# Segment softmax of a graph layer: a running maximum with decaying sums, and its arguments made by TensorE

**Profile.** How to read it: one execution, slowest core, us unless ns; L and a number is a source line. 1 busy time by engine, 2 the same in 40 slices (tenths; PEclk the granted TensorE clock), 3 DMA queues, 4 the chain that set the end, 5 groups by cost and what they waited for, 6 DMA issues and landing times. The chain is left out here.

```text
span 1392.4 us, 23066 instructions
## 1 busy us (share of the span) xinstructions
PE 981.5 (70%) x6779; PEld 797.5 (57%) x6779; DVE 1144.0 (82%) x1292; ACT 858.9 (62%) x2161; POOL 992.3 (71%) x1052
## 2 busy tenths in 40 slices
PE   1766766677111223558999999999997888988871
PEld 1655656555001112446777777777775667777761
DVE  4999999688999997966888888888885688888870
ACT  2888888455068887745666666666664455555530
POOL 4777777677876777777777767777776077777775
PEclk9999999899555555668999999999998899999985
DMA  5888888997894114673656666677665455545420
GB/s 131 263 288 285 279 283 271 284 237 217 339 408 151 52 52 134 197 236 99 204 197 207 205 200 225 218 234 243 229 232 187 133 154 168 170 149 177 153 65 16
DMA packets 148047, 277.57 MB, mean 199 GB/s; under 512 B 51448, under 2 KB 81502, under 8 KB 147870
## 3 DMA queue, kind: packets, MB, share of 16 engines
q1 hardware_dynamic: 113278, 227.11, 48.3%
q0 software_dynamic: 34720, 49.90, 13.1%
HBM read 156.48 MB, written 121.97 MB: 200 GB/s over the span
## 5 line engine op out<-in xcount | busy, mean ns | idle before, releaser
L852 PEld LDWEIGHTS psum<-w_sb,yb 128*128 128x128 f32 x2352 | 279.5, 195 | 78.5 <-issue 70.2
L852 PE MATMUL psum<-w_sb,yb 128*128 128x64 f32 x2352 | 292.1, 278 | 18.7 <-DVE x1b L1467 15.6
L455 POOL DMA_INDIRECT out_dram<-reg_m,put_idx x196 | 195.3, 997 | 107.9 <-issue 94.3
L1067 ACT ACTIVATE yb<-psum,vecs 128x1024 f32<-128x1024 f32 (+1 forms) x154 | 179.2, 1164 | 117.2 <-PE psum L809 112.9
L412 POOL DMA_INDIRECT gb<-in_x_dram,dst_idx x196 | 200.4, 1022 | 69.2 <-issue 61.6
L438 POOL DMA_INDIRECT agg_tab<-reg_m,put_idx x196 | 196.7, 1003 | 62.4 <-issue 62.4
L412 POOL DMA_INDIRECT gb<-in_x_dram,src_idx x196 | 185.5, 946 | 74.0 <-issue 59.4
L412 POOL DMA_INDIRECT gb<-agg_tab,src_idx x196 | 185.7, 948 | 64.0 <-issue 59.4
L712 PE MATMUL psum<-hb 128*128 128x129 f32 x784 | 105.1, 289 | 81.4 <-DVE hb L1207 81.4
L881 PE MATMUL psum<-wa_blk,h1t 128*128 128x128 f32 x980 | 151.2, 286 | 0.2 <-ACT h1t L1074 0.2
L712 PEld LDWEIGHTS psum<-hb 128*128 128x128 f32 x784 | 95.8, 199 | 92.5 <-DVE hb L1207 80.4
(11 more groups left out here) (187 smaller groups left out, 2167.4 us busy)
## 6 DMA issues: line engine op xcount, KB each, us to landing
reg_a<-in_x_dram SPq DMA_DIRECT2D x98, 512.0 KB, 5.9
ht_node<-reg_m SPq DMA_DIRECT2D x49, 512.0 KB, 3.5
reg_a<-ht_node SPq DMA_DIRECT2D x49, 512.0 KB
agg_tab<-zeros SPq DMA_DIRECT2D x50, 500.0 KB, 8.9
out_dram<-reg_a SPq DMA_DIRECT2D x48, 512.0 KB, 3.0
xb<-x_src SPq DMA_DIRECT2D x28, 448.0 KB, 5.0
xb<-x_dst SPq DMA_DIRECT2D x28, 448.0 KB, 3.5
x_src<-gb POOLq DMA_DIRECT2D x14, 448.0 KB, 5.8
```

The lines of the kernel that those rows point to most:

```text
L455: e.indirect_dma_start(out, bass.IndirectOffsetOnAxis(ap=put_idx[:, tile_cols(c, t)], axis=0), dest_x1[c % 4][:, t * D:(t + 1) * D], None, ...
L852: mm = e.matmul(w_bank(ch, u)[:, (2 * j + a) * D:(2 * j + a + 1) * D], yb[u][:, (a * 4 + j) * P:(a * 4 + j + 1) * P], w2_sb[:, :], start=T ...
L1067: e.activation(yb[u][:, :].rearrange("p (a q) -> p a q", a=2)[:, :, 0:n * P], ps_z[:, :, 0:n * P], ACT.Relu, bias=shift_c, scale=scale_c). ...
```

**Timings so far.**

| | us |
|---|---|
| median of 3 runs (range) | 1404.74 (1399.15 to 1405.38) |
| the profiled execution: time, span | 1394.16, 1392.4 |
| busy: VectorE, GpSimd, TensorE, ScalarE | 1144.0, 992.3, 981.5, 858.9 |

**Computes.**

```python
msg = relu(h[src] + edge_attr @ W_edge) + 1e-7
max_per = segment_max(msg, dst)
exp_s = exp(msg - max_per[dst])
sum_per = segment_sum(exp_s, dst)
alpha = exp_s / (sum_per[dst] + 1e-16)
agg = segment_sum(msg * alpha, dst)
```

**Modification.** The sums are no longer taken against the segment's maximum but against the running one, and each step of a scan multiplies the sum so far by the decay exp(m[i-1] - m[i]), or by 0 where a segment begins. The reversed scans and the subtraction on VectorE go away. TensorE makes both arguments in one PSUM buffer of 896 columns: for the decays `-m[i] + m[i-1]` and a flag of -1e30 at the beginnings (a bf16 product with two rows of flags, read back from a table in DRAM chunk by chunk, the first four chunks ahead of the source stage, the others behind the zero stores), for the exponentials `-m + a`. ScalarE takes a second exponential per chunk, into SBUF.

```diff
+        e_sum = [hin[n][:, 0:W] for n in range(2)]
+        decay = [x1b[n][:, 0:W] for n in range(2)]
...
+        ps_arg, ps_exp, ps_inv = (psum[:, n:n + 2, :].rearrange("p a b -> p (a b)")[:, 0:W] for n in (2, 4, 6))
...
+        arg_pieces = ((0, 4 * P), (4 * P, W))
...
+            def load_begins(c):
+                first = 1 if c == 0 else 0
+                e.dma_start(begin[c % 4][0:2, first:W], begin_tab[:, c * W + first:(c + 1) * W])\
+                    .then_inc(begin_in[c % 4], 16)
...
+                    e.wait_ge(begin_put, 32)
+                    for c in range(4):
+                        load_begins(c)
...
                 zero(i)
             e.dma_start(bias_sb[:, :].rearrange("p (t d) -> p t d", d=D),
                         b_out.rearrange("(a t d) -> a t d", a=1, t=1).to_broadcast([P, 8, D])).then_inc(bias_in, 16)
+            for c in range(4, EC):
+                e.wait_ge(decay_arg, c - 3)
+                load_begins(c)
             e.wait_ge(agg_made, EC)
...
+            def decay_args(c):
+
+                max_ready(c)
+                wait_past(e, exp_made, c)
+                e.wait_ge(begin_in[c % 4], (c // 4 + 1) * 16)
+                for a, b in arg_pieces:
+                    skip = 1 if c == 0 and a == 0 else 0
+                    m = c * W + a
+                    e.matmul(ps_arg[:, a:b], minus[:, :], reg_m[:, m:c * W + b],
+                             start=True, stop=False, skip_group_check=True)
+                    e.matmul(ps_arg[:, a:b], half_sel[0:2, :], begin[c % 4][0:2, a:b],
+                             start=False, stop=False, skip_group_check=True)
+                    mm = e.matmul(ps_arg[:, a + skip:b], ident[:, :], reg_m[:, m + skip - 1:c * W + b - 1],
+                                  start=False, stop=True, skip_group_check=True)
+                mm.then_inc(decay_arg, 1)
+
+            def exp_args(c):
+
+                e.wait_ge(decay_made, c + 1)
+                for a, b in arg_pieces:
+                    e.matmul(ps_arg[:, a:b], minus[:, :], reg_m[:, c * W + a:c * W + b],
+                             start=True, stop=False, skip_group_check=True)
+                    mm = e.matmul(ps_arg[:, a:b], ident[:, :], reg_a[:, c * W + a:c * W + b],
+                                  start=False, stop=True, skip_group_check=True)
+                mm.then_inc(exp_arg, 1)
...
+            decay_args(0)
+            exp_args(0)
+            for c in range(EC + 2):
+                if c + 1 < EC:
+                    decay_args(c + 1)
+                if c >= 2:
+                    turn_agg(c - 2)
+                if c + 1 < EC:
+                    exp_args(c + 1)
+                if c == EC - 1:
                     bring_sums()
...
+            def exponent(c):
+                e.wait_ge(exp_arg, c + 1)
+                wait_past(e, a_summed, c)
+                e.activation(ps_exp, ps_arg, ACT.Exp).then_inc(exp_made, 1)
+
+            def decays(c):
+                e.wait_ge(decay_arg, c + 1)
+                wait_past(e, a_summed, c - 1)
+                e.activation(decay[c % 2], ps_arg, ACT.Exp).then_inc(decay_made, 1)
+
+            def logarithm(c):
...
+            decays(0)
+            for c in range(EC + 2):
+                if c < EC:
+                    exponent(c)
+                if 1 <= c <= EC:
+                    logarithm(c - 1)
+                if c + 1 < EC:
+                    decays(c + 1)
+                if 1 <= c <= EC:
+                    inverse(c - 1)
+                if c >= 2:
+                    end_rows(c - 2)
...
+            e.tensor_scalar(begins[0:HT, :, :], goes_on[0:HT, :, :], -1.0, FAR_BELOW, ALU.add, ALU.mult)\
+                .then_inc(flags_made, 1)
...
-            for c in reversed(range(EC)):
-                m = reg_m[:, c * W:(c + 1) * W][:, ::-1]
-                wait_past(e, max_made, EC - 1 - c)
-                e.tensor_tensor_scan(m, same[:, c * W + 1:(c + 1) * W + 1][:, ::-1], m,
-                                     edge_max if c == EC - 1 else reg_m[:, (c + 1) * W:(c + 1) * W + 1],
-                                     ALU.mult, ALU.max).then_inc(max_made, 1)
-            e.wait_ge(max_made, EC)
-
-
-            def argument(ch):
-                m, a = reg_m[:, cols(ch)], reg_a[:, cols(ch)]
-                e.wait_ge(msg_made, ch.c + 1)
-                e.tensor_tensor(m, a, m, ALU.subtract).then_inc(arg_made, 1)
-
-            def running_sums(ch, first, last):
-                m, a, keep = reg_m[:, cols(ch)], reg_a[:, cols(ch)], same[:, cols(ch)]
-                e.wait_ge(exp_made, ch.c + 1)
-                if not first:
-                    e.wait_ge(e_summed, ch.c)
-                e.tensor_tensor_scan(m, keep, ps_exp, 0.0 if first else before_col(reg_m, ch), ALU.mult, ALU.add)\
-                    .then_inc(e_summed, 1)
...
+            e.tensor_tensor(reg_m[:, BORDER], reg_m[:, BORDER], edge_max, ALU.max).then_inc(max_linked, 1)
+
+
+            def running_sums(c):
+                a = reg_a[:, c * W:(c + 1) * W]
+                e.wait_ge(decay_made, c + 1)
+                e.wait_ge(exp_made, c + 1)
+                if c:
+                    e.wait_ge(e_summed, c)
+                if c >= 2:
+                    e.wait_ge(newton_a, c - 1)
+                e.tensor_tensor_scan(e_sum[c % 2], decay[c % 2], ps_exp, e_sum[1 - c % 2][:, W - 1:W] if c else 0.0,
+                                     ALU.mult, ALU.add).then_inc(e_summed, 1)
+                e.wait_ge(e_summed, c + 1)
                 e.scalar_tensor_tensor(out=ps_exp, in0=a, scalar=MSG_EPS, in1=ps_exp, op0=ALU.add, op1=ALU.mult)\
                     .then_inc(weighted, 1)
...
+                e.wait_ge(weighted, c + 1)
+                if c:
+                    e.wait_ge(a_summed, c)
+                e.tensor_tensor_scan(a, decay[c % 2], ps_exp, reg_a[:, c * W - 1:c * W] if c else 0.0,
+                                     ALU.mult, ALU.add).then_inc(a_summed, 1)
...
+            for c in range(EC + 1):
+                if c < EC:
+                    running_sums(c)
+                if c >= 1:
+                    newton(c - 1)
+                    aggregated(c - 1)
+                if c == EC - 1:
+                    link_sums()
```

More of the change, by code:

```diff
@@ L39 @@
 SOFTMAX_EPS = 1e-16
+FAR_BELOW = 1e30
 def ds(start, size):
@@ L143, in build @@
     same_tab = nc.dram_tensor("same_tab", [2, HALF + P], U8, kind="Internal").ap()
+    begin_tab = nc.dram_tensor("begin_tab", [2, HALF + P], BF16, kind="Internal").ap()
     inv_tab = nc.dram_tensor("inv_tab", [2, HALF], F32, kind="Internal").ap()
@@ L164, in build @@
         blocks = sb("blocks", [P, P])
+        minus = sb("minus", [P, P])
+        half_sel = sb("half_sel", [P, P], BF16)
         ones_col = sb("ones_col", [P, 1])
@@ L190, in build @@
         goes_on8 = sb("goes_on8", [P, 2, P], U8)
+        begins = sb("begins", [P, 2, P], BF16)
         passed = sb("passed", [P, 2, P + 1])
@@ L220, in build @@
         agg_t = yb
+        begin = [b[:, :].bitcast(BF16) for b in (*ht, *h1t)]
+        e_sum = [hin[n][:, 0:W] for n in range(2)]
+        decay = [x1b[n][:, 0:W] for n in range(2)]
         raw = [reg_m[:, n * 2 * P:(n + 1) * 2 * P].bitcast(I32) for n in range(3)]
@@ L243, in build @@
         ps_mean2, ps_rstd2 = ([psum[:, 0, (2 * s + n) * BT:(2 * s + n + 1) * BT] for s in range(2)] for n in range(2))
-        ps_link = psum[:, 4, 256:258]
+        ps_arg, ps_exp, ps_inv = (psum[:, n:n + 2, :].rearrange("p a b -> p (a b)")[:, 0:W] for n in (2, 4, 6))
+        ps_link = ps_arg[:, 0:2]
+        ps_link_max = psum[:, 7, 511:512]
+        arg_pieces = ((0, 4 * P), (4 * P, W))
         ps_msg = [ps_z, psum[:, 5:7, :]]
         ps_msg_flat = [m.rearrange("p a b -> p (a b)") for m in ps_msg]
-        ps_exp = ps_msg_flat[0][:, 0:W]
-        ps_inv = ps_msg_flat[1][:, 0:W]
         const_made, raw_filled, raw_in, idx_float, idx_step, idx_turned, idx_made = \
@@ L271, in build @@
             (sem(n) for n in ("ea_turned", "ea_copied", "msg_made", "run_made", "edges_set", "dest_h", "v_made"))
-        max_made, link_ps, max_linked, arg_made, exp_made, weighted, e_summed, a_summed = \
-            (sem(n) for n in ("max_made", "link_ps", "max_linked", "arg_made", "exp_made", "weighted",
+        begin_put, begin_in, gram_kept = sem("begin_put"), sem4("begin_in"), sem("gram_kept")
+        link_ps, max_linked, decay_arg, decay_made, exp_arg, exp_made, weighted, e_summed, a_summed = \
+            (sem(n) for n in ("link_ps", "max_linked", "decay_arg", "decay_made", "exp_arg", "exp_made", "weighted",
                               "e_summed", "a_summed"))
@@ L295, in build @@
         block = ctx.enter_context(nc.Block())
-        CONSTS = 26
+        CONSTS = 31
         WEIGHTS = 11
@@ L373, in note, with diagonal @@
                 made += 1
-            def diagonal(ap, base, step=-1):
+            def diagonal(ap, base, step=-1, fill=1.0):
                 e.wait_ge(const_made, made)
```

(134 more changed lines are left out.)

**Effect.** The kernel now needs 2.7% more time.

| | before | after |
|---|---|---|
| median, us (range, 3 runs each) | 1404.74 (1399.15 to 1405.38) | 1441.54 (1434.89 to 1445.71) |
| the profiled execution: time, span | 1394.16, 1392.4 | 1434.89, 1433.2 |
| busy: VectorE | 1144.0 | 1105.1 |
| busy: TensorE | 981.5 | 1086.1 |
| busy: ScalarE | 858.9 | 868.7 |

The ratio after/before is 1.0268, with a 95% interval of 1.0194 to 1.0342: slower, by 36.8 us between the medians; the whole interval lies above 1, but whether the loss reaches 2% is not certain. VectorE is 39 us less busy, and the kernel takes longer.

A forecast was written before the change was run, and what follows sets the result against it. VectorE was taken to pace the unhidden softmax stretch before; now flags at 438 us, plus 105 for ten chunks, plus a 19.4 us tail end it near 563, 32 us later, a few returning: 1434 us, between 1412 and 1468.

The forecast's parts named there:

- The main cause: Softmax stretch: flag loads of chunks 4 to 13 queue on SyncE behind fifty zero stores and the bias load, stalling all engines.
- the four early chunks would be through by 400 to 425 us: Softmax stretch: four chunks finish by 400 to 425 us, then all engines wait for the fifth chunk's flags.
- the wait would end at about 438 us: Softmax stretch, fifth chunk: its flags land at 421 us at the earliest, more likely about 438 us.
- a chunk would take 10.5 us as a serial loop: Softmax loop: one argument buffer makes TensorE products, table load and exponentials serial, 10.5 us; ten chunks end at 543 us.
- the change could come out 6 us faster: Softmax stretch: flags at 421 us, loop 8.5 us, stretch ends at 525 us, kernel 1399 us; chance of faster 0.08.
- the tail would take 19.4 us: End of the softmax stretch: the tail takes 19.4 us as before, so the stretch ends near 563 us.
- a few microseconds would return in the next stage: Stage after the softmax stretch: a few microseconds return, because its rows will lie ready.
- the shift would go through to the end: Softmax stretch to kernel end: nothing hides the stretch, so its end, 32 us later, shifts the kernel's end.
- TensorE would run at 2.4 GHz: Softmax loop: TensorE runs at 2.4 GHz; staying at 1.2 GHz would mean a 17 us loop and a 1500 us kernel.

**Why the prediction was right.**

The measured 1441.54 us lies 7.5 us above the predicted 1434 and inside its range of 1412 to 1468. The main cause is the one forecast; that the number came so near is in part luck, as several terms of the sum were off and cancelled.

**The main cause.** The changed kernel is slower because the softmax loop stands still for 49.0 us, before its fifth chunk, until the flags that mark the beginnings of segments in that chunk land. They are 3.5 KB, and SyncE issues them behind fifty 500 KB stores and a 256 KB load. With the same loads put between the stores the wait was gone and the kernel took 1398.78 us, 0.9923 (0.9891 to 0.9956) of the kernel before; on ScalarE's queue, with the stores left where they were, 1398.54 us. With the flags ahead of the 256 KB load alone the wait was 34.6 us and the ratio 1.0124. So 34.6 us of it are the stores and 14.4 us the bias load.

**That the four early chunks would be through by 400 to 425 us, and then everything would wait.** They were through at 395.2 us, 5 us ahead of the earliest time forecast. VectorE, TensorE and ScalarE then waited, as forecast, and the earlier start of the wait cost nothing more, since its end is set by the queue.

**That the wait would end at about 438 us, and not before 421.** It ended at 443.0 us, when the bias load had landed (442.5 us). The term was 5 us short: the bias landing time read from the trace before, about 442 us, was the better figure, since the flags stood behind it, and it was discounted without a reason.

**That a chunk would take 10.5 us as a serial loop.** This term was mis-sized: 9.78 us measured. The sum put the table load of 1.28 us between TensorE's decay arguments and their exponential. In the running loop ScalarE makes the logarithm and loads the table while TensorE makes the arguments, and is still idle for 0.69 us before they are ready, so the table load adds nothing. The other way, two products of 1.77 us and the flag product were put at 3.7 us together, which leaves the flag product under 0.2 us; it took 0.71 us, and the decay arguments about 4.3 us. The loop through both engines was the right mechanism all the same: without the flag product a chunk took 9.10 us, all of it ScalarE's work. That the last exponential ended at 544.0 us, where 543 had been forecast, is luck: the wait ended 5 us late, the first products after it took 3 us longer than usual, and ten shorter chunks gave back 7 us.

**That the change could come out 6 us faster, with the flags at 421 us and 8.5 us a chunk.** This rival failed on both conditions. The flags came at 443.0 us, and 8.5 us is VectorE's own work, while ScalarE's own was 9.10 us even without the flag product.

**That the tail would take 19.4 us, as before.** It took 22.3 us (544.0 to 566.3). In the new order VectorE makes the Newton step and the quotient of the chunk before (549.3 to 552.7 us) ahead of the linking of the sums, for which the last logarithm waits; before, the linking came first (517.8 us, the Newton step behind it). That is read from the two traces; no run puts the order back.

**That a few microseconds would return in the next stage.** Missed: that stage, of the destinations, took 92.1 us against 93.1, one microsecond.

**That the shift would go through to the end.** Right: the stretch ended 35.2 us later, and the medians differ by 36.8 us.

**That TensorE would run at 2.4 GHz.** Right for the running loop: the granted clock was 1.00 from 450 us on. After the long wait it was at its lower level of 1.2 GHz, and the first decay arguments took 7.3 us (443.0 to 450.3) where 4.3 us are the rule.

**Where the gain went.** The change takes 29.6 us of reversed scans and fourteen subtractions of 1.08 us off VectorE, 44.7 us in all. With the wait gone (flag loads between the stores) the stretch ended 12.6 us earlier than before, at 518.5 against 531.1 us, and the medians differ by 8.4 us. The first chunk's first sum, before, and the first and the last chunk's, with the flag loads between the stores:

```profile
389.23 2.02 DVE L1285 TENSOR_TENSOR_SCAN reg_m<-same,psum 128x896 f32<-128x896 uint8 x1 [1.27 <-ACT psum L995]
...
369.51 2.02 DVE L1363 TENSOR_TENSOR_SCAN hin<-x1b,psum 128x896 f32<-128x896 f32 x1 [14.93 <-ACT psum L1070]
...
496.27 2.08 DVE L1363 TENSOR_TENSOR_SCAN hin<-x1b,hin,psum 128x896 f32<-128x896 f32 x1 [0.36 <-ACT psum L1070]
```

By the two traces:

| part of the stretch, us | before | flag loads between the stores |
|---|---|---|
| its start | 356.1 | 354.0 |
| start to the first sum | 33.1 | 15.5 |
| first sum to the last chunk's first sum | 122.5 | 126.8 |
| from there to the end | 19.4 | 22.2 |

Of the 12.6 us, 2.1 are only the earlier start, which the kernel before shows too from one profile to another (356.1 and 355.3 us). Of the 29.6 us of scans 17.6 are kept: the new loop has to fill, with the arguments of the first chunk on TensorE and two exponentials in a row, before VectorE has anything to do. The subtractions bring nothing: the pace goes from VectorE, 9.7 us a chunk in the running loop, to ScalarE and TensorE, 9.78 us. The middle part is even 4.3 us longer, 2.0 us of it because the second chunk's first sum came 7.5 us behind the first chunk's before and 9.5 us behind it now. The tail gives back 2.8 us more. In the changed kernel itself the first sum to the last chunk's took 177.6 us, 50.8 more than here, which is the wait and the slow products behind it.

No other cost of the work on TensorE is seen: with twenty extra products per chunk in the kernel before, the time rose by 0.27% (0.05 to 0.50), in its trace by 4.1 us in the tail of the stretch, and the node stage behind opened at the same low clock with and without them. This added less to TensorE than the change does (busy 46.2 against 57.0 of 70 us), so it bounds such a cost and does not exclude a small one.

**What to carry to other kernels.**

Before a small load goes at the end of a program's DMA queue, read what stands ahead of it there: here 3.5 KB landed only when the stores and the 256 KB load issued before them had. A bulk transfer that nothing waits for soon, such as the zeroing of a table, is best issued in pieces with the small loads between them, or the small loads take another engine's queue; the two came out alike here. And work taken from the pacing engine is worth only as much as the next engine has to spare: here VectorE gave 1.08 us a chunk, and the loop through ScalarE and TensorE, with one exponential more, had nothing to spare.

**What the runs showed of the hardware.**

- A 3.5 KB load issued at 417.6 us landed at about 443 us behind a backlog on its own queue; on another engine's queue the same loads cost the loop nothing while the DMA engines moved 408 GB/s.
- TensorE ran all or most of the first 20 us of the node stage at its lower level of 1.2 GHz, busy 17.4 of 20 us at a granted clock of 0.50 to 0.59, in the changed kernel and its four variants, and at 0.51 in the second profile of the kernel before and in that with the busy TensorE; the first profile of the kernel before had 0.86 in the same place. One profile is not enough to put a few microseconds in such a stage down to a change.
